# Scores and exponentials of a softmax kept in their PSUM bank, normalised into SBUF

**Profile.** The page is one execution under the profiler, slowest core; times in us unless marked ns, Lnnn a source line. Parts: engine busy times, 40 slices in busy tenths (PEclk is TensorE's granted clock), DMA queues, the critical chain, the costliest instruction groups (busy, mean ns, idle before and its releaser), DMA issues.

```text
span 293.0 us, 5629 instructions; the slowest of 8 cores (287.4 to 293.0 us)
## 1 busy us (share of the span) xinstructions
PE 261.3 (89%) x1865; PEld 235.8 (80%) x1865; DVE 225.2 (77%) x702; ACT 158.7 (54%) x403; POOL 171.0 (58%) x144
## 2 busy tenths in 40 slices
PE   7399897979699897799999989999999999978996
PEld 2298887879698686799999976578899999577995
DVE  2887988897988679965557898768888888589643
ACT  2249665758565345576555653126666665335541
POOL 0567796886953434797933672220888886046460
PEclk9599999999999998999999999999999999999999
DMA  6624656354454303647441260001355547033100
GB/s 117 190 73 134 182 131 194 93 158 132 151 132 148 110 2 107 180 137 198 138 133 42 79 179 34 2 0 36 110 144 144 147 147 208 8 106 108 57 0 18
DMA packets 16155, 32.29 MB, mean 110 GB/s; under 512 B 2048, under 2 KB 2816, under 8 KB 16128
## 3 DMA queue, kind: packets, MB, share of 16 engines
q1 hardware_dynamic: 15408, 31.53, 38.0%
q10 hardware_dynamic: 720, 0.41, 0.6%
HBM read 31.80 MB, written 0.13 MB: 109 GB/s over the span
## 4 chain that ended last, share of the span: by engine, by line
PE 43%; DVE 40%; ACT 9%; issue 4%; POOL 2%; DMA 2%; SPq 0%; DVEq 0%; ACTq 0%
PE bank L1046 26%; DVE work L752 10%; ACT work L511 6%; DVE work L736 4%; DVE QK L717 3%; PE bank L1086 3%; PE bank L1147 3%; PE bank L1191 2%; DVE Vl L706 2%; PE bank L1257 2%; DVE work L833 2%; PE bank L1158 2%; DVE rt L368 2%; DVE ry L374 2%; DMA X<-x_dram 2%
## 5 line engine op out<-in xcount | busy, mean ns | idle before, releaser
L423 POOL TENSOR_TENSOR ring_l<-raw,ring_h 128x512 fp32r<-128x512 f32 (+1 forms) x82 | 114.8, 1415 | 79.4 <-ACT ring_h L481 77.9
L481 ACT ACTIVATE ring_h<-raw 128x512 fp32r<-128x512 f32 (+1 forms) x67 | 44.5, 683 | 0.7 <-DMA raw<-att_dram 0.7
L511 ACT ACTIVATE work<-work,nmax 128x256 f32<-128x256 f32 (+1 forms) x48 | 22.5, 468 | 27.3 <-DVE nmax L736 27.3
L1046 PE MATMUL bank<-ring_h,hT 128*128 128x256 f32 (+1 forms) x200 | 35.9, 301 | 0.0
L752 DVE TENSOR_SCALAR work<-work,rinv 128x256 f32<-128x256 f32 (+1 forms) x48 | 35.0, 756 | 1.1
L826 DVE SCALAR_TENSOR_TENSOR work<-work,bank 128x192 f32<-128x192 f32 (+2 forms) x54 | 15.8, 333 | 21.5 <-ACT work L566 21.4
L423 POOL TENSOR_TENSOR kept_l<-raw,kept_h 128x768 fp32r<-128x768 f32 (+2 forms) x18 | 29.6, 1652 | 3.4 <-ACT kept_h L481 2.7
L1046 PEld LDWEIGHTS bank<-ring_h,hT 128*128 128x128 f32 x200 | 30.2, 189 | 0.0
L1046 PE MATMUL bank<-kept_h,hT 128*128 128x384 f32 (+2 forms) x144 | 28.7, 322 | 0.0
L1046 PE MATMUL bank<-hT,ring_h 128*128 128x256 f32 x192 | 28.1, 283 | 0.0
L1147 PE MATMUL bank<-QK 128*128 128x128 f32 (+1 forms) x144 | 27.1, 306 | 1.2 <-DVE QK L725 1.0
(11 more groups left out here) (159 smaller groups left out, 629.9 us busy)
## 6 DMA issues: line engine op xcount, KB each, us to landing
raw<-att_dram SPq DMA_DIRECT2D x68, 256.0 KB, 2.9
raw<-gu_dram SPq DMA_DIRECT2D x18, 384.0 KB, 3.5
raw<-dn_dram SPq DMA_DIRECT2D x10, 384.0 KB, 3.4
raw<-gu_dram SPq DMA_DIRECT2D x4, 256.0 KB, 2.9
raw<-gu_dram SPq DMA_DIRECT2D x2, 352.0 KB, 3.3
raw<-dn_dram SPq DMA_DIRECT2D x2, 256.0 KB, 3.0
X<-x_dram SPq DMA_DIRECT2D x2, 128.0 KB, 3.7
mask<-mask_dram ACTq DMA_DIRECT2D x1, 192.0 KB, 7.1
```

Source lines behind the costliest of these rows:

```text
L423: nc.gpsimd.tensor_tensor(lo, raw_place(n), hi.bitcast(F32), ALU.subtract)\
L481: nc.scalar.activation(place(piece)[0], raw_place(n), ACT.Copy).then_inc(act_rounded, 1)
L511: last = nc.scalar.activation(probs[g % 2][:, a:b], scored[g % 2][:, a:b], ACT.Exp, bias=nmax[:, q:q + 1], scale=-1.0, accum_out=rsum[:, q ...
L1046: last = nc.tensor.matmul(o, a, b, start=start and n == 0, stop=stop and n == len(hi + lo) - 1, skip_group_check=not (start and stop))
```

**Old kernel.**

| what | value |
|---|---|
| time, median of 3 runs | 295.94 us (294.88 to 296.43) |
| span of the profiled execution, slowest core (core 2) | 293.0 us |
| span of all cores in it | 287.4 to 293.0 us |
| busy share of the span: PE, VectorE, GpSimd, ScalarE | 89%, 77%, 58%, 54% |
| mean granted TensorE clock of core 2 | 0.983 |
| share of the chain that ended last: PE, VectorE, ScalarE | 43%, 40%, 9% |
| first attention, 37 to 105 us: PE, VectorE, GpSimd busy | 58.96, 55.64, 46.49 us of 68 |
| second attention, 180 to 252 us: PE, VectorE, GpSimd busy | 69.00, 60.06, 42.51 us of 72 |

**Task.**

```python
scores = jnp.einsum('bqhd,bkhd->bhqk', q, k) / np.sqrt(HD).astype(np.float32)
scores = jnp.where(causal, scores, jnp.float32(-1000000000.0))
attn = jax.nn.softmax(scores, axis=-1)
ao = jnp.einsum('bhqk,bkhd->bqhd', attn, v).reshape(b, s, H * HD) @ wo
```

**Change tried.** The masked scores are written back to the score bank instead of an SBUF buffer, and the exponentials likewise, so both operations read and write the same PSUM bank in place. The normalisation reads the bank and writes the SBUF buffer that the transposes read. The waits follow: scores of head j wait for the normalisation of head j-2 (not for its masking), the normalisation waits for the transposes of head j-2, and the masking and the exponentials lose their waits for a free buffer.

```diff
--- before.py
+++ after.py
@@ -179,7 +179,6 @@
         PT_both, PTh, PTl = hl("PT", 2 * 384)
         Ch, Cl = sb("Ch", 2 * S, F32R), sb("Cl", 2 * S, F32R)
         work = sb("work", 3584)
-        scored = [work[:, 384 * s:384 * s + 384] for s in range(2)]
         probs = [work[:, 768 + 384 * s:768 + 384 * s + 384] for s in range(2)]
         tanh_t = [work[:, 1536 + WIDEST * s:1536 + WIDEST * s + WIDEST] for s in range(2)]
         hid_t = [work[:, 2304 + WIDEST * s:2304 + WIDEST * s + WIDEST] for s in range(2)]
@@ -504,11 +503,10 @@
                 def exponentials(j):
                     g = H * L + j
                     act.wait_ge(masked, g + 1)
-                    after(act, probsT_done, g - 1)
                     for t in QUERY_TILES[L]:
                         a, b = ((0, P), (P, 384))[t]
                         q = 2 * (g % 2) + t
-                        last = nc.scalar.activation(probs[g % 2][:, a:b], scored[g % 2][:, a:b], ACT.Exp,
+                        last = nc.scalar.activation(score_bank(g)[:, a:b], score_bank(g)[:, a:b], ACT.Exp,
                                                     bias=nmax[:, q:q + 1], scale=-1.0,
                                                     accum_out=rsum[:, q:q + 1])
                     last.then_inc(exp_done, 1)
@@ -729,12 +727,11 @@
 
                     g = H * L + j
                     dve.wait_ge(scores_done, g + 1)
-                    after(dve, exp_done, g - 1)
                     def least(t, added):
                         a, b = ((0, P), (P, 384))[t]
                         q = 2 * (g % 2) + t
                         return v.tensor_tensor_reduce(
-                            out=scored[g % 2][:, a:b], in0=score_bank(g)[:, a:b], in1=added[:, a:b],
+                            out=score_bank(g)[:, a:b], in0=score_bank(g)[:, a:b], in1=added[:, a:b],
                             scale=-SCALE, scalar=3.0e38, op0=ALU.add, op1=ALU.min,
                             accum_out=nmax[:, q:q + 1])
                     for t in QUERY_TILES[L]:
@@ -746,10 +743,11 @@
                     dve.wait_ge(exp_done, g + 1)
                     q = slice(2 * (g % 2) + QUERY_TILES[L][0], 2 * (g % 2) + TILES)
                     link(v.reciprocal(rinv[:, q], rsum[:, q]))
+                    after(dve, probsT_done, g - 1)
                     for t in QUERY_TILES[L]:
                         a, b = ((0, P), (P, 384))[t]
                         q = 2 * (g % 2) + t
-                        last = v.tensor_scalar(probs[g % 2][:, a:b], probs[g % 2][:, a:b],
+                        last = v.tensor_scalar(probs[g % 2][:, a:b], score_bank(g)[:, a:b],
                                                rinv[:, q:q + 1], None, ALU.mult)
                     last.then_inc(probs_ready, 1)
 
@@ -1135,7 +1133,7 @@
                 def scores(j):
                     g = H * L + j
                     pe.wait_ge(qk_hi, g + 1)
-                    after(pe, masked, g - 1)
+                    after(pe, probs_ready, g - 1)
                     qk = (QKh[:, 512 * (g % 2):512 * (g % 2) + 512], QKl[:, 512 * (g % 2):512 * (g % 2) + 512])
 
                     passes = [(0, 0, m) for m in range(len(tiles))]
```

**Predicted.** The prediction took the softmax loop to bound the two attention stages; about 9 us saved in the first and 5 us in the second made about 14, of which it kept 13, giving 283 us, between 278 and 290.

**Effect.** The kernel now needs 3.9% less time.

The changed kernel takes 283.5 us, median of four runs (282.54 to 285.49), against 295.55 us for the kernel before, measured beside it. The ratio is 0.961, with a 95% interval of 0.956 to 0.966. The span of the profiled execution went from 293.0 to 280.5 us. Times and ratios are of executions in the usual state; four slower ones, all of the kernel with only the masking in the bank, are left out.

What follows compares the result with a forecast made beforehand.

Steps and rivals of the forecast that it cites:

- contention: Softmax normalisation, both attentions: VectorE and GpSimd contend for SBUF, stretching it up to 3.12 us per head; a PSUM source avoids it.
- The rival that the forecast named: Softmax normalisation: writing SBUF beside GpSimd stalls whatever the source; 0.1 us more per head, about 299 us; slower: chance 0.03.
- About 0.41 us for 128x256, some 0.7 us for both tiles of a head, steadily.: Normalisation reading PSUM: 0.41 us instead of 815 ns on average for 128x256, some 0.7 us per head, without long ones.
- Masking and exponentials cost the same.: Softmax loop: masking and exponentials keep their sizes and only write PSUM instead of SBUF, counted as equal.
- The later release of the score bank costs nothing.: Softmax loop: no cost, because scores of head j are already issued behind the transposes of head j-1.
- First attention: 4.78 us per head at best, 9 us less.: First attention: all steps approach TensorE's 4.78 us; three heads 16.43 to 14.34 us, about 9 us less over 13 heads.
- Second attention: 5 us less over seven pairs of heads.: Second attention, VectorE on the chain: every second normalisation falls from 1.17 to 0.41 us, 0.76 us per pair.
- Together 14, I keep 13.: Both attentions: about 14 us saved in sum, 13 kept since TensorE and GpSimd's weight rounding lie close behind.

**Why the prediction was right, and which of its terms were off.**

The forecast was 283 us; 283.5 us was measured, against 295.55 us before.

The main cause is the one it named. In the kernel before, the softmax normalisation on VectorE read and wrote SBUF while GpSimd subtracted weights in SBUF, and it was held until GpSimd's running operation ended: on the slowest core single instructions took up to 1936 ns, the undisturbed ones 285 (128x128) and 350 ns (128x256). The forecast spoke only of contention; what the trace shows is a full hold, as all 136 normalisations over 0.6 us on the eight cores ended 0.08 to 0.16 us behind the end of a GpSimd operation. After the change it reads the PSUM bank, and none of the 48 takes over 485 ns there, though GpSimd's busy time is the same (171.0 and 170.9 us). The rival that the forecast named, a hold that comes with writing SBUF, is out: the result still goes to SBUF. Two kinds of run show that this is the whole gain. With the exponentials alone moved to the bank, so that the normalisation reads PSUM, the kernel took 283.65 us; with the masking alone moved, so that the normalisation still reads SBUF, the ratio to the kernel before was 0.998 (0.994 to 1.003). And with GpSimd's work on the attention weights cut to 32 of 512 columns, the kernel before went from 294.77 to 279.37 us without the change and with all its waits as they were, and the changed kernel, at 283.5 us without the cut, only to 281.19 us.

The Trainium skill, in "SBUF — State Buffer", section "Who interferes with whom", says that a VectorE `tensor_scalar` may run in a mode that takes a pair of SBUF ports shared with GpSimd, and that whichever of the two issues first keeps the pair for its whole instruction while the other blocks. The trace agrees on VectorE's side: the pair of normalisations that began at 44.59 us ended 0.15 us behind the end of a GpSimd subtraction. The Trainium skill, in "VectorE: DVE Perf Modes", section "Why PSUM operands drop a tier", says that a PSUM operand excludes that mode, and that fp32 then runs at the basic rate. The trace agrees: the 128x256 normalisation from the bank is not held, and from 128x128 to 128x256 it grows from 352 to 480 ns, by 128 ns, where the undisturbed one from SBUF grows from 285 to 350 ns, by 65 ns, half as much.

Point by point:

- "About 0.41 us for 128x256, some 0.7 us for both tiles of a head, steadily." Steady it is, but 0.48 us and 0.74 us. The size had been taken from a subtraction that reads a bank in 0.415 us, another operation.
- "Masking and exponentials cost the same." Nearly: the 128x256 masking went from 418 to 444 ns and the reading of its row minimum from 83 to 141 ns, 84 ns more on VectorE, while the exponential went from 501 to 444 ns, 57 ns less on ScalarE.
- "The later release of the score bank costs nothing." The first attention after the change runs with TensorE on the chain without a gap from head to head (32.89 to 85.30 us), so no wait for a bank shows there.
- "First attention: 4.78 us per head at best, 9 us less." This term was too small. The step taken as TensorE's floor had begun behind a long normalisation, and its first transposes took 0.55 us in place of 0.33. The floor is 4.47 us, so three heads went from 16.43 to 13.41 us, 3.0 us less where the forecast had 2.1. Over 13 heads that would be 13 us; the stage became 10.55 us shorter (100.4 to 89.85 us, medians of the cores), because not every head had been held as long: the last four steps took 18.75 us before and 17.19 us after.
- "Second attention: 5 us less over seven pairs of heads." This term was too large: 3.0 us (70.5 to 67.5). Per pair it was nearly right: 7.24 us became 6.59 us, 0.65 against the 0.76 of the forecast. But the first heads had been held less, so that twelve heads together gained 3.5 us, and the start and the end of the stage lost the rest. There is a floor here too: the kernel before with GpSimd's work cut, with a normalisation of 0.35 us, also runs at 3.29 us per head, with TensorE alone on its chain. From head to head a faster normalisation brings no more; over the whole stage it does, by 1.1 us (66.4 us with the cut, 67.5 us after the change).
- "Together 14, I keep 13." The two attention stages gave 13.55 us, and 12.05 us were left in the time. The stretch between them became 1.7 us longer, for which the forecast had no term. The same kind of hold shows there: two VectorE instructions that scale the weights of the experts, 128x16 each, took 1.86 to 1.88 us as a pair where one was held and 3.44 to 3.54 us where both were, the second ending 0.03 us behind a GpSimd operation. Both were held on four of the eight cores before and on seven after. The cores with one held need 79.6 to 79.9 us for the stretch, the others 80.4 to 83.1 us. Besides, the granted TensorE clock there was 0.98 on all cores before, and 0.96 on three of them after, which are among those seven and the three slowest there (82.2 to 83.1 us). Why the second instruction meets GpSimd more often after the change, and why the clock fell, is open.

That the forecast came out within 0.5 us is luck on top of a right mechanism: an underestimate of 1.5 us in one stage and an overestimate of 2 us in the other nearly cancelled, and the 1 us held back, for TensorE and GpSimd lying close behind, met a loss of 1.7 us that had another cause.

**What to carry to other kernels.**

When the VectorE instructions of one line have a median of 0.36 us and a maximum of 1.94 us, look at what GpSimd runs at its start and at its end: a hold that ends 0.15 us behind a GpSimd operation is paid by whatever waits for the result. Here a PSUM source made the instruction slower when it is alone (0.48 for 0.35 us) and kept it free of the hold, so expect it to pay only where GpSimd is busy and the instruction is on the chain; with GpSimd's work cut, the same change made no gain (281.19 against 279.37 us). A floor for TensorE's pace should be read from a step that did not begin behind a stall.

**What the runs showed of the hardware that was not expected.**

- The exponential on ScalarE over 128x256 takes 501 ns from SBUF to SBUF, 468 ns from SBUF to PSUM (only the exponentials moved to the bank), 472 ns from PSUM to SBUF (only the masking moved) and 444 ns within the bank (the changed kernel).
- Reading out the row minimum after a masking takes 83 ns when the masked scores go to SBUF and 141 ns when they go to PSUM.
- Even operations on one column are held: in the kernel before, a VectorE multiplication of 128x1 from SBUF to SBUF (L368) has a median of 219 ns and a maximum of 1776 ns, that one ending 0.02 us behind the end of two GpSimd subtractions; after the change, which does not touch it, the maximum is 1771 ns.
